# A vision block with tree-routed leaves: slots given out group by group, scatters spread over attention, and one padded weight array

### What does this kernel compute?

```python
h = tokens(x)                                   # 64 images, 36 patches + 1 class token, D = 256
h = h + attention(layernorm(h))                 # 16 heads of 64, no softmax
y = layernorm(h)
for tree in "qkv":                              # depth 4, 16 leaves of width 64
    cur = 0
    for _ in range(4):
        cur = 2 * cur + 1 + (y @ node_w[cur] + node_b[cur] >= 0)
    leaf = cur - 15
    out[tree] = relu(y @ w1[leaf] + b1[leaf]) @ w2[leaf] + b2[leaf]
h = h + softmax(q @ k.T / 16) @ v               # per image
```

### Which lines change?

Slots are now given out per group. A leaf that needs a new block takes the next free one as it fills, so a token's slot is known once its group is counted; the tokens of a group that pass the end of their leaf's last block are moved by an offset. The work (`read_counts`, `take_blocks`, `end_blocks`, `find_moved`, `place_tokens`, `name_blocks`) is spread over five steps of the attention two groups later. Tiles of the first four groups are scattered in the same order, from a normalised copy that is now double-buffered, so the second normalising of these tiles (`keep`) is gone. The word of leaves is summed by a small matmul after the last group, and one signal frees it for all trees. Both layers of a leaf lie in one array, padded to 128 partitions, and the copy of a step's second leaf brings both layers at once.

```diff
-            for g in range(GROUPS - 2):
-                keep(g)
+                if g >= 3:
+                    pool.wait_ge(xn2_ready, g - 2)
+                    for tree in range(TREES):
+                        scatter(g - 3, tree)
             normalise2(GROUPS - 2)
+            pool.wait_ge(xn2_ready, GROUPS - 2)
+            for tree in range(TREES):
+                scatter(GROUPS - 3, tree)
...
             for tree in range(TREES):
-                pool.wait_ge(slots_ready, tree + 1)
-                for t in range(TILES):
-                    nc.gpsimd.indirect_dma_start(xs[tree][:, :], bass.IndirectOffsetOnAxis(ap=slots[:, tree, t:t + 1], axis=0),
-                                                 xn_all[0:R, t, :], None).then_inc(scattered[tree], 16)
+                for g in range(GROUPS - 2, GROUPS):
+                    scatter(g, tree)
...
+            def take_blocks(g):
+                was, now = g % 2, (g + 1) % 2
+                step(nc.vector.tensor_tensor(seen[:, now, :], counts[:, GT, :], seen[:, was, :], ALU.add))
+                step(nc.vector.tensor_scalar(fresh[:, :], seen[:, now, :], 1.0 / B, (B - 0.5) / B - 0.5, ALU.mult, ALU.add))
+                step(nc.vector.tensor_scalar(turnover[:, :], fresh[:, :], ROUND, None, ALU.add))
+                step(nc.vector.tensor_scalar(held[:, now, :], turnover[:, :], -ROUND, float(B), ALU.add, ALU.mult))
+                step(nc.vector.tensor_tensor(fresh[:, :], held[:, now, :], held[:, was, :], ALU.subtract))
+                step(nc.vector.tensor_tensor_scan(turnover[:, :], thr_sb[:, 1, :], fresh[:, :], 0.0, ALU.mult, ALU.add))
+
+            def end_blocks(g):
+                was, now = g % 2, (g + 1) % 2
+                step(nc.vector.tensor_tensor(by_tree(ends[:, now, :]), by_tree(turnover[:, :]),
+                                             by_tree(ends[:, was, :])[:, :, LEAVES - 1:LEAVES].to_broadcast([R, TREES, LEAVES]),
+                                             ALU.add))
+                step(nc.vector.tensor_tensor(turnover[:, :], ends[:, now, :], held[:, now, :], ALU.subtract))
+                step(nc.vector.tensor_tensor(turnover[:, :], turnover[:, :], shift[:, was, :], ALU.subtract))
+                step(nc.vector.scalar_tensor_tensor(fresh[:, :], fresh[:, :], 0.0, turnover[:, :], ALU.is_gt, ALU.mult))
+                step(nc.vector.tensor_tensor(shift[:, now, :], shift[:, was, :], fresh[:, :], ALU.add))
+                nc.vector.tensor_tensor(seen_at[:, now, :], seen[:, now, :], shift[:, now, :], ALU.add)
+                step(nc.vector.tensor_tensor(held_at[:, now, :], held[:, now, :], shift[:, now, :], ALU.add))
...
+            def place_tokens(g):
+                nt, cut = width(g), tiles_of(g, 0, width(g))
+                step(nc.vector.tensor_tensor(before[:, 0:nt, :], before[:, 0:nt, :], moved[:, 0:nt, :], ALU.add))
+                step(nc.vector.tensor_tensor(moved[:, 0:nt, :], before[:, 0:nt, :], chosen[:, cut, :], ALU.mult))
+                step(nc.vector.tensor_reduce(slot_of[:, 0:nt, :].rearrange("p t e -> p (t e)"),
+                                             moved[:, 0:nt, :].rearrange("p t (e l) -> p (t e) l", l=LEAVES), AX.X, ALU.add))
+                nc.vector.tensor_copy(slots[:, :, cut].rearrange("p e t -> p t e"), slot_of[:, 0:nt, :]).then_inc(slots_ready, 1)
...
-            rank_tokens(last_g - 1)
+            read_counts(last_g - 1)
+            take_blocks(last_g - 1)
+            end_blocks(last_g - 1)
+            find_moved(last_g - 1)
+            place_tokens(last_g - 1)
             route_bits(last_g)
             choose(last_g)
-            rank_tokens(last_g)
...
+            name_blocks(last_g - 1)
+            read_counts(last_g)
+            take_blocks(last_g)
+            end_blocks(last_g)
+            find_moved(last_g)
+            place_tokens(last_g)
+            name_blocks(last_g)
+            dve.wait_ge(words_done, 1)
+            nc.vector.tensor_copy(leaf_row[:, :], side[0:1, 0:NCHUNKS]).then_inc(leaf_ready, 1)
...
-                for h in range(PAIR):
-                    nc.vector.tensor_copy(w_sb[:, i % W_BUFS, h, :], w1_sb[tree][:, bass.ds(leaves[h] * UP_PACK, UP_PACK)]
-                                          ).then_inc(w_staged, 1)
-                nc.vector.tensor_copy(w2b_sb[0:UP_COLS, i % W_BUFS, :], w2_sb[tree][0:UP_COLS, bass.ds(leaves[1] * D, D)]
-                                      ).then_inc(w_staged, 1)
+                packs = leaf_sb[tree][:, :, :].rearrange("p l n -> p (l n)")
+                nc.vector.tensor_copy(w_sb[:, i % W_BUFS, :], packs[:, bass.ds(leaves[0] * LEAF_PACK, UP_PACK)]).then_inc(w_staged, 1)
+                nc.vector.tensor_copy(wb_sb[:, i % W_BUFS, :], packs[:, bass.ds(leaves[1] * LEAF_PACK, LEAF_PACK)]).then_inc(w_staged, 1)
...
-            keep_running(24)
-            pe.wait_ge(leaf_ready, TREES)
+            keep_running(16)
+
+            pe.wait_ge(named, GROUPS)
+            pe.wait_ge(counts_read, GROUPS)
+            for tree in range(TREES):
+                last = nc.tensor.matmul(side[0:1, tree * CHUNKS:(tree + 1) * CHUNKS], leaf_sum[:, tree:tree + 1],
+                                        digits_sb[:, 1:1 + CHUNKS], start=True, stop=True, skip_group_check=True)
+            last.then_inc(words_done, 1)
+            keep_running(2)
+            pe.wait_ge(leaf_ready, 1)
             words = []
             for tree in range(TREES):
                 words += load_leaves(pe.engine, tree)
                 keep_running(4)
-            keep_running(22)
```

More of the change, by code:

```diff
@@ L37 @@
 UP_PACK = KD * LEAF_W + 2
-W1_TREE, W2_TREE = LEAVES * UP_PACK, LEAVES * D
+LEAF_PACK = UP_PACK + D
+W_TREE = LEAVES * LEAF_PACK
 ROUND = 1.5 * 2.0 ** 23
@@ L73 @@
 XS_BUFS, W_BUFS, XT_BUFS, H_BUFS, Y_BUFS = 10, 3, 3, 3, 3
-PLACE = W1_TREE + W2_TREE
+PLACE = W_TREE
 AT_XN = 0
@@ L79 @@
 AT_W = AT_XS + XS_BUFS * D
-AT_W2B = AT_W + -(-W_BUFS * PAIR * UP_PACK // 8) * 8
-AT_XT = AT_W2B + W_BUFS * D
+AT_WB = AT_W + -(-W_BUFS * UP_PACK // 8) * 8
+AT_XT = AT_WB + -(-W_BUFS * LEAF_PACK // 8) * 8
 AT_H = AT_XT + XT_BUFS * KD * STEP
@@ L86, with build_program @@
 AT_PROBST = AT_PROBS + W
-AT_W2 = AT_PROBST + TILES * ROWS
 BEHIND = 2 * 2 * W + 2 * GT * D + 2 * GT * 2 * ROWS + 2 * 2 * W + 2 * KD * W
-assert AT_W2 + W2_TREE <= ARENA + BEHIND and W1_TREE <= AT_W2 - AT_SOFT
+assert max(AT_SOFT + W_TREE, AT_PROBST + TILES * ROWS) <= ARENA + BEHIND
 assert PLACE >= TILES * D and AT_Q >= WT and AT_K <= WK and AT_XS <= WO
-def build_program(nc, x, weights, pos, tok, ident, cols, bo, bv, mask, mask_bias, steer, prefix, node_w, thr, iota, w1, w2, out):
+def build_program(nc, x, weights, pos, tok, ident, cols, bo, bv, mask, mask_bias, steer, prefix, node_w, thr, digits, leaf_w, out):
     f32, f32r, bf16, i32 = mybir.dt.float32, mybir.dt.float32r, mybir.dt.bfloat16, mybir.dt.int32
@@ L126, in build_program @@
         xs_sb = over("xs", AT_XS, [128, XS_BUFS, D])
[L127 to L130, removed]
+        leaf_sb = [over(f"leaf_{t}", at, [128, LEAVES, LEAF_PACK]) for t, at in enumerate((AT_Q, AT_K, AT_SOFT))]
+        w_sb = over("w", AT_W, [128, W_BUFS, UP_PACK])
+        wb_sb = over("wb", AT_WB, [128, W_BUFS, LEAF_PACK])
         xsT = over("xsT", AT_XT, [128, XT_BUFS, KD, STEP])
@@ L168, in build_program @@
         before = sb("before", [R, GT, LR])
-        before_own = sb("before_own", [R, GT, LR])
-        rank = sb("rank", [R, TILES, TREES])
+        moved = sb("moved", [R, GT, LR])
+        counts = sb("counts", [R, GT + 1, LR])
+        slot_of = sb("slot_of", [R, GT, TREES])
+        slots = sb("slots", [R, TREES, TILES], i32)
         seen = sb("seen", [R, 2, LR])
-        filled = sb("filled", [R, LR])
-        ends = sb("ends", [R, LR])
-        starts = sb("starts", [R, LR])
+        held = sb("held", [R, 2, LR])
+        ends = sb("ends", [R, 2, LR])
+        shift = sb("shift", [R, 2, LR])
+        seen_at = sb("seen_at", [R, 2, LR])
+        held_at = sb("held_at", [R, 2, LR])
+        fresh = sb("fresh", [R, LR])
+        turnover = sb("turnover", [R, LR])
+        past = sb("past", [BLOCKS, LR])
+        leaf_now = sb("leaf_now", [BLOCKS, TREES])
+        leaf_new = sb("leaf_new", [BLOCKS, TREES])
+        leaf_sum = sb("leaf_sum", [BLOCKS, TREES])
+        leaf_row = sb("leaf_row", [1, NCHUNKS], i32)
         neg_max = sb("neg_max", [R, GT])
@@ L248, in build_program @@
         before_done = sem("before_done")
-        rank_step = sem("rank_step")
-        rank_ready = sem("rank_ready")
-        sort_step = sem("sort_step")
+        counts_read = sem("counts_read")
+        page_step = sem("page_step")
         slots_ready = sem("slots_ready")
+        named = sem("named")
+        words_done = sem("words_done")
         leaf_ready = sem("leaf_ready")
@@ L426, in load_weights @@
             def load_weights(tree):
-                sp.dma_start(w1_sb[tree][:, :], w1[tree, :, :]).then_inc(w_in[tree], 16)
```

(90 more changed lines are left out.)

55 lines of the change are left out of this document (13 added, 42 removed).

### What did one profiled run look like?

The page is one execution under the profiler, slowest core; times in us unless marked ns, Lnnn a source line. Parts: engine busy times, 40 slices in busy tenths (PEclk is TensorE's granted clock), DMA queues, the critical chain, the costliest instruction groups (busy, mean ns, idle before and its releaser), DMA issues.

```text
span 610.9 us, 13652 instructions
## 1 busy us (share of the span) xinstructions
PE 568.0 (93%) x5121; PEld 473.4 (77%) x5121; DVE 334.6 (55%) x903; ACT 191.6 (31%) x461; POOL 201.2 (33%) x170
## 2 busy tenths in 40 slices
PE   4699999999999999999999999887779999999795
PEld 4689989999988998899889998775656555555584
DVE  5546263545636364544735453644805888777365
ACT  5232022201221012311221112111004878877462
POOL 0042011200321021400420039020577777777473
PEclk9799999999999999999999999997889999999799
DMA  9699100200002000000000000028637999998445
GB/s 321 253 376 389 38 1 1 92 1 2 2 0 92 1 1 1 22 25 1 2 0 2 2 2 1 1 85 214 183 93 240 289 279 312 332 289 245 125 125 180
DMA packets 49403, 70.55 MB, mean 115 GB/s; under 512 B 6169, under 2 KB 40329, under 8 KB 48761
## 3 DMA queue, kind: packets, MB, share of 16 engines
q1 hardware_dynamic: 43004, 54.54, 26.8%
q0 software_dynamic: 6336, 15.15, 8.9%
HBM read 38.34 MB, written 31.33 MB: 114 GB/s over the span
## 4 chain that ended last, share of the span: by engine, by line
PE 87%; DVE 6%; issue 3%; ACT 1%; DMA 1%; POOL 1%; DVEq 0%; ACTq 0%
PE bank L1118 18%; PE bank L1157 11%; PE bank L1107 10%; PE bank L1076 8%; PE bank L1132 7%; PE bank L1145 7%; PE bank L1353 6%; PE bank L1324 5%; PE bank L1313 4%; PE bank L1333 3%; PE bank L1406 2%; PE bank L1362 2%; PE bank L1186 2%; PE bank L1386 1%; PE bank L1174 1%
## 5 line engine op out<-in xcount | busy, mean ns | idle before, releaser
L1118 PE MATMUL bank<-sb_xT,sb_arena 128*128 128x448 f32 (+1 forms) x576 | 120.6, 356 | 2.6 <-DVE sb_v_sb L773 1.9
L1118 PEld LDWEIGHTS bank<-sb_xT,sb_arena 128*128 128x128 f32 x576 | 99.3, 190 | 11.6 <-issue 3.8
L587 ACT ACTIVATE sb_q_sb<-bank,sb_cols_sb 128x448 f32<-128x448 f32 (+1 forms) x48 | 29.0, 604 | 192.1 <-PE bank L1118 192.1
L782 DVE TENSOR_SCALAR sb_k_sb<-bank,sb_cols_sb 128x448 f32<-128x448 f32 (+1 forms) x48 | 31.0, 645 | 92.6 <-PE bank L1118 92.6
L534 POOL DMA_INDIRECT xs<-over_xn_all,sb_x_raw x66 | 62.6, 948 | 40.8 <-DVE sb_x_raw L967 20.9
L1157 PE MATMUL bank<-sb_arena,sb_pairT 128*112 128x256 f32 x528 | 73.9, 288 | 0.0
L1107 PE MATMUL bank<-sb_arena,sb_xT 128*112 128x256 f32 x528 | 69.1, 288 | 1.4 <-DVE sb_xT L766 1.4
L1157 PEld LDWEIGHTS bank<-sb_arena,sb_pairT 128*112 128x112 f32 x528 | 64.7, 175 | 6.1 <-issue 0.4
L659 ACT ACTIVATE over_hid<-bank,over_w 64x64 f32<-64x64 f32 x162 | 50.3, 310 | 60.4 <-PE bank L1324 54.4
L1107 PEld LDWEIGHTS bank<-sb_arena,sb_xT 128*112 128x112 f32 x528 | 65.3, 181 | 2.3 <-issue 1.7
L594 ACT ACTIVATE sb_pairT<-bank 128x448 fp32r<-128x448 f32 (+1 forms) x48 | 24.7, 514 | 110.4 <-PE bank L1145 110.4
(11 more groups left out here) (113 smaller groups left out, 806.3 us busy)
## 6 DMA issues: line engine op xcount, KB each, us to landing
xs<-sb_xT SPq DMA_DIRECT2D x3, 3456.0 KB, 19.7
over_xs<-xs SPq DMA_DIRECT2D x81, 128.0 KB
ys<-over_y SPq DMA_DIRECT2D x81, 128.0 KB
sb_x_raw<-x SPq DMA_DIRECT2D x11, 672.0 KB, 6.2
over_w<-w SPq DMA_DIRECT2D x6, 1040.0 KB
sb_h_all<-weights SPq DMA_DIRECT2D x9, 512.0 KB, 5.5
out<-over_out SPq DMA_DIRECT2D x5, 448.0 KB, 3.4
xs<-over_xn_all,sb_x_raw POOLq DMA_INDIRECT x66, 2.6
```

The source lines that it names most:

```text
L1118: last = nc.tensor.matmul(bank[:, 0:nt * R], in_w(at, k, 128 * j, 128, a), xT[:, b, k, 0:nt * R], start=(n == 0), stop=(n == 5))
```

### How fast was the old version?

| what | us |
|---|---|
| median of three runs (613.24 to 615.10) | 614.33 |
| the profiled execution's own time | 612.93 |
| its span in the trace | 610.9 |
| TensorE busy | 568.0 (93%) |
| VectorE busy | 334.6 (55%) |
| GpSimd busy | 201.2 (33%) |
| the 66 scatters, busy | 62.6 |

### What was predicted before the run?

The prediction took a serial bridge between attention and the first token block, with GpSimd scattering all 22 tiles of tree 0, as the bound. Sum: 614.3 - 11.5 + 3 - 2 = 604 us, range 597 to 609.

### Faster or slower?

Faster: a run takes 0.99% less time than it did.

The changed kernel took 607.22 us (median, 606.5 to 609.97) against 613.80 us (five executions each): a ratio of 0.9901, 95% interval 0.9883 to 0.9919. The forecast was 604, range 597 to 609. It is faster, by 6.6 us where 10 were forecast. A kernel's time is everywhere the median of those executions that lie within 1.5% of its fastest.

A forecast was written before the change was run, and what follows sets the result against it.

The forecast's parts named there:

- the bridge: Between attention's last matmuls and the first token block: leaf words behind fillers become the gate, block turned near 452, 11.5 us saved.
- the leaf loop: In the loop over leaves: three copies become two and scatters are gone, bringing about 2 us.
- 1 us of low clock at the start of the loop: After the bridge: about 1 us lost to low clock, since the removed warm-up fillers followed a stretch at 0.69.
- about 2 us in attention, mostly hidden: In attention: four longer VectorE chains and sharing with 48 scatters cost about 2 us, TensorE at full clock, VectorE half busy.
- The other side: VectorE chains delay TensorE 3 to 4 us in each of four groups, weights and scatters hold tokens until 460; 618 us; slower 0.06.

### Why was the prediction right about the gain and wrong about its size?

**What decided the outcome.** The stretch between attention and the leaf loop became 10.7 us shorter (45.7 to 35.1 us), attention ended 9.1 us later (at 427.0 instead of 417.9 us), and the leaf loop with what follows became 2.0 us shorter. The slot operations that the change puts on VectorE during attention are the whole of the loss: with them and the scatters moved behind attention, its middle part (between the path counts, the matmuls that turn routing bits into leaves, of the first and of the fifth group) took 234.1 us, as long as before the change (234.2); with the scatters alone moved there it took 244.0, as in the changed kernel.

**In the range partly by luck.** The three parts add up to 3.6 us gained between the two traces, and 3.6 off the 613.8 us of the kernel before would be 610.2, outside the range. The medians lie 6.6 us apart, since the traced execution of the changed kernel was 1.9 us slower than its median and that of the old one 0.9 faster; what makes these 3 us is open.

**Right: the bridge.** The forecast said that tokens would be ready early and that the leaf words, summed behind sixteen fillers and loaded with four fillers each, would set the first block, 11.5 us sooner. Measured from attention's end it was 10.7. Before the change the tokens had set it: with 22 fillers (matmuls without a use, which keep TensorE busy) taken out of the old kernel the first block still turned at 463.2 us, 8.4 us after TensorE ran dry, when its load arrived. The slots came out at 443.8, which less the 9.1 us delay is the 435 that was forecast. The tokens were later than forecast: they were to be turned at 442, which is 451.1 with the delay, and their loads were only issued at 451.75. This cost nothing: with all scatters behind attention the loads were issued 9.1 us later still, and the bridge took the same 35.1 us. That the words and their fillers set its end is read from the timeline, where TensorE goes from them to the first block without a wait; no run shortened them.

**Right in size, its parts not shown: the leaf loop.** About 2 us were forecast from two weight copies instead of three and from scatters gone, and 2.0 came. With the copies changed but the scatters left behind attention the loop part took 146.4 us, between 147.3 and 145.2: at face value 0.9 us from the copies and what goes with them and 1.2 from the scatters. But these are single traces, and executions of the changed kernel alone differ by 3.5 us. The forecast's 1 us of low clock at the start of the loop did not come: from 462 to 480 us the granted clock was 1.00.

**Wrong: about 2 us in attention, mostly hidden.** The step reasoned from shares: TensorE at full clock, VectorE half busy, so the added operations (25 small ones a group in place of 4) would fit in the gaps. They cost 9.8 us between the path counts of the first and of the fifth group: 3.5, 3.6, 1.1 and 1.6 us. VectorE's queue is in order, and results that TensorE waits for stand behind the added operations; the share says nothing of that. In each of the first two groups the trace accounts for the whole loss:

- Two of the operations start just as GpSimd's normalising runs and take 1.91 and 1.94 us instead of 0.21, 3.4 us more per group. The old kernel had a smaller meeting in that place: four operations of VectorE took 2.66 us where they now take 1.38.
- VectorE so comes late to the next group's normalising, and TensorE waits 1.78 us for it, where it did not wait before.
- After that wait TensorE's granted clock was 0.73 for 3 us and 0.70 for 3 more (in the second group 0.62 for 2 us and 0.68 for 3; each a mean over time at its two levels, 2.4 and 1.2 GHz), and the score matmuls of one step took 1.51 us instead of 1.04. By these rows the low clock costs an estimated 1.7 us, and with the wait that is the 3.5 us.

The Trainium skill, in "SBUF — State Buffer", section "Who interferes with whom", says that a VectorE instruction with two SBUF inputs contends with a GpSimd instruction that reads SBUF, and that the one that comes second is blocked until the first is done. The trace agrees: the subtraction that started 0.05 us behind GpSimd's operation ended with it.

Runs with a shorter wait bear this out. With seven of the added operations, those that find where blocks end, issued ahead of the reciprocal that releases GpSimd instead of behind it, TensorE stood still 0.9 us from 200 to 250 us instead of 1.9, its clock stayed at 1.00, and the first two groups lost 1.3 and 1.2 us. With three such operations added to the old kernel behind the reciprocal it stood still 1.0 us, again at 1.00, and they lost 1.2 and 1.1. So over 2 of the 3.5 us in each of these two groups come with the longer wait and the low clock behind it.

How much of the 9.8 us is the meeting and how much the mere work can't be cut cleanly. With those seven issued early attention took 240.0 us, 4.0 less, and the kernel 605.3; but then GpSimd met the next group's normalising, which took 3.91 us, and in the last group TensorE waited 2.3 us for GpSimd. The three operations added to the old kernel cost attention 3.2 us where they met GpSimd and 1.5 where they did not, 1.7 apart, and the times of the two, 617.1 and 616.2 us, are not apart. From 1.7 to 4.0 us is what these runs give for the meeting; that the rest is work standing in the queue is argued, not shown.

**The scatters beside attention were blamed in vain.** The forecast let VectorE share with 48 of them. With all of them behind attention (the tiles of the first four groups then hold other tokens, in the same number and size) its middle part took the same 244.0 us. They also were not what shortened the bridge, which stayed 35.1 us: that came from slots being final per group, so that scattering could start at 431.9 us with most slots known. What they bring in the bridge is slack for the tokens, 9.1 us that the leaf words do not let the kernel use. The kernel with all scatters behind attention took 611.7 us, 4.4 more than the changed one; the two traces show 2.1 of that, 0.9 up to attention's end and 1.2 in the loop.

**The other side.** The forecast's rival, 3 to 4 us lost in each of four groups, held for the first two groups (3.5 and 3.6 us) and not for the other two (1.1 and 1.6). Its second half, tokens held until 460 us by weights and scatters, did not come: loads were issued at 451.75.

### What carries over to other kernels?

Work moved beside a saturated engine is not free because its own engine is half busy. What counts is whether an instruction that the saturated engine waits for stands behind it in the in-order queue; check it at each place of insertion, not by the share of busy time. Count the clock too: here a wait of 1.8 us was followed by nearly as much again in low clock, and in the runs that stood still 0.9 to 1.0 us in the same stretch the clock did not fall. Keep small VectorE operations with two SBUF inputs away from the instruction that releases a GpSimd pass, and look what they meet when moved. And when a chain is shortened, the next gate is worth reading too: here it was the 14.5 us from the sum of the leaf words (447.59) to the first block (462.08), spent on loading words and on fillers, which took over once the tokens came early.

### What did the runs show of the hardware?

Before the leaf loop, fillers matter out of proportion. With 22 of them gone from the old kernel TensorE waited 8.4 us for its first block, went into the loop at a granted clock of 0.50 (1.2 GHz), and stayed there until about 607 us although its busy column read 20.00 of 20 us stretch after stretch (matmul ends are modelled in the profile, so this column does not show how densely the engine works); the kernel took 675.9 us instead of 613.8. The changed kernel took the same 22 out, but had twelve among the word loads, the last of them right up to 462.08, and none of that wait, and its loop ran at 1.00. How near it is to the other outcome the variant with all scatters behind attention hints at: five of its six executions took 611.3 to 614.0 us at a mean granted clock of 0.956 to 0.969, and one took 682.1 at 0.839, as low as in the kernel without the 22 fillers (0.841 to 0.863). In the traced one of the five TensorE waited 0.21 us for its first block. There is no trace of the long one, so that its loop ran at the low clock is a guess from its mean. The Trainium skill, in "TensorE: Matmul & The Clock Gate", section "What's actually happening", says that the low clock is the default and that activity releases it. The fall agrees with this; a loop that the profile shows as busy for some 140 us and that is not released does not, and here the measurement decides. What in the loop kept it low was not tried.
